# Graph network on one core: order of the first loads in layer 0 (keys, table portions, first strips, source numbers)

### What is the reference?

```python
h = relu(layernorm(x))                                   # 12500 nodes x 128
h = relu(h @ enc_w1.T + enc_b1) @ enc_w2.T + enc_b2
for w in conv_w:                                         # 5 layers
    m = h @ w
    agg = segment_sum(m[src], dst, num_segments=n_nodes) # 200000 edges, sorted by dst
    gi, gh = agg @ gru_wih.T + gru_bih, h @ gru_whh.T + gru_bhh
    r, z = sigmoid(ir + hr), sigmoid(iz + hz)            # the thirds of gi and gh
    n = tanh(i_n + r * h_n)
    h = (1 - z) * n + z * h
out = relu(relu(h) @ dec_w1.T + dec_b1) @ dec_w2.T + dec_b2
return x + sigmoid(out)
```

### What was edited?

In layer 0 SyncE stores the keys and loads the keys of the first two chunks before anything else, then the old state of the first chunk. The seven portions of the table, which were issued one after the other at that place (portion 0 ahead of the key loads), are now issued one at the end of each of the steps 4 to 10. `FIRST_STRIP` goes from 9 to 8, so strip units and the first loads of `raw` come one step earlier and the units are spread over one step more. VectorE puts the first source numbers into `src_stage` before it waits for the keys.

```diff
--- before.py
+++ after.py
@@ -69,7 +69,7 @@
 
 
 AHEAD, FRONT, LIGHT = 6, 12, 7
-FIRST_BUILT, FIRST_STRIP = 6, 9
+FIRST_BUILT, FIRST_STRIP, FIRST_PORTION = 6, 8, 4
 
 
 
@@ -687,14 +687,11 @@
                 sp.wait_ge(state_stored, 16 * CHUNKS)
                 sp.wait_ge(keys_out, KEY_BANKS)
                 sp.dma_start(keys, edge_keys).then_inc(keys_stored, 16)
-                load_portion(0, 0, LAST)
-                sp.wait_ge(key_cols_there, 1)
-                load_old(k.order[0], J, 0, None)
                 sp.wait_ge(keys_stored, 16)
                 load_keys(0)
                 load_keys(1)
-                for portion in range(1, PORTIONS):
-                    load_portion(0, portion, LAST)
+                sp.wait_ge(key_cols_there, 1)
+                load_old(k.order[0], J, 0, None)
                 def states_and_tables(step):
                     for chunk, t in k.active(step):
                         n, j = k.order.index(chunk), LAST_J if chunk == LAST else J
@@ -731,6 +728,8 @@
                             after_unit(n)
                         else:
                             after_set(n)
+                    if 0 <= step - FIRST_PORTION < PORTIONS:
+                        load_portion(0, step - FIRST_PORTION, LAST)
                     if step == FIRST_STRIP - 1:
                         load_piece(k, 0, 0)
                         load_piece(k, 0, 1)
@@ -1468,14 +1467,14 @@
                         if t == 4:
                             low_halves(n + CHUNKS, j, r_ps)
 
+                stage_src(c0 - 1, 1)
+                stage_src(c0, 0)
                 dve.wait_ge(keys_out, KEY_BANKS)
                 ops.tensor_copy(key_cols, h_old[0][:, 0:KEYS].bitcast(I32)).then_inc(key_cols_there, 1)
                 for cols in cols_ps:
                     ops.tensor_copy(cols, numbers[:, 0:ROWS].bitcast(F32)).then_inc(cols_there, 1)
                 dve.wait_ge(cols_there, len(cols_ps))
                 dve.wait_ge(key_cols_there, 1)
-                stage_src(c0 - 1, 1)
-                stage_src(c0, 0)
                 stage(k, c0 - 1)
                 select(k, c0 - 1, STEPS - 1)
                 select_next(k, c0 - 1, STEPS - 1, STEPS)
```

### What does the profiler show before the change?

One profiled execution on the slowest core, in us unless ns is written; L12 is line 12 of the kernel. 1 busy time (PEld: TensorE's weight loads), 2 busy tenths in 40 slices (PEclk: granted clock), 3 DMA queues, 4 the chain that ended last, 5 costly groups with the idle time before them and its releaser, 6 DMA issues.

```text
span 5248.5 us, 64565 instructions
## 1 busy us (share of the span) xinstructions
PE 4732.1 (90%) x21812; PEld 3572.8 (68%) x21812; DVE 2298.7 (44%) x5897; ACT 3621.0 (69%) x3295; POOL 3768.1 (72%) x3931
## 2 busy tenths in 40 slices
PE   4489999999899999988999999899999989999997
PEld 3256666666577777767777777677777767777775
DVE  7487777877523333332333333233333333333333
ACT  3367778777577777756777776667767757777773
POOL 2577777777577777776777777677777767777776
PEclk9799999999999999999999999999999999999998
DMA  5888888889877777787777778677777876777774
GB/s 188 264 239 257 257 254 266 260 242 271 273 216 227 223 224 220 228 275 223 220 226 218 222 227 287 213 220 228 220 223 224 266 240 212 216 213 217 215 220 142
DMA packets 698864, 1217.23 MB, mean 232 GB/s; under 512 B 272561, under 2 KB 427826, under 8 KB 698434
## 3 DMA queue, kind: packets, MB, share of 16 engines
q1 hardware_dynamic: 510512, 699.21, 43.7%
q0 software_dynamic: 187616, 512.28, 32.0%
q10 hardware_dynamic: 434, 1.81, 0.1%
HBM read 1025.00 MB, written 187.96 MB: 231 GB/s over the span
## 4 chain that ended last, share of the span: by engine, by line
POOL 44%; PE 26%; issue 16%; DMA 5%; ACT 4%; DVE 3%; SPq 1%; POOLq 0%; DVEq 0%; ACTq 0%
POOL messages L864 44%; PE four_ps L1781 12%; PE four_ps L1765 4%; PE agg_ps L1691 3%; ACT counts L1032 2%; DMA messages<-table,src_stage 2%; ACT room L1012 1%; DMA raw<-adjacency 1%; PE four_ps L1636 1%; SPq L653 1%; DMA adjacency<-room 1%; PE agg_ps L1698 1%; DMA h_old<-states 1%; PE r_ps L1728 0%; DVE gate_r L1222 0%
## 5 line engine op out<-in xcount | busy, mean ns | idle before, releaser
L864 POOL DMA_INDIRECT messages<-table,src_stage x3887 | 3734.3, 961 | 1396.3 <-issue 1160.3
L1032 ACT ACTIVATE counts<-raw 128x2048 fp32r<-128x2048 uint8 x1736 | 2840.1, 1691 | 578.6 <-PE four_ps L1781 425.8
L1781 PE MATMUL four_ps<-counts,parts 128*128 128x512 f32 x12152 | 3039.7, 405 | 76.3 <-ACT counts L1032 41.1
L1781 PEld LDWEIGHTS four_ps<-counts,parts 128*128 128x128 f32 x12152 | 2292.5, 190 | 650.0 <-issue 153.9
L1321 DVE TENSOR_TENSOR selection<-agg_ps,dst_stage 128x1024 fp32r<-128x1024 bf16 (+1 forms) x489 | 594.9, 1217 | 2223.6 <-PE agg_ps L1698 2222.6
L1691 PE MATMUL agg_ps<-messages,selection 128*128 128x256 f32 x3887 | 627.4, 306 | 241.2 <-DMA messages<-table,src_stage 240.7
L1691 PEld LDWEIGHTS agg_ps<-messages,selection 128*128 128x128 f32 x3887 | 532.9, 197 | 281.2 <-DMA messages<-table,src_stage 279.9
L1012 ACT ACTIVATE room<-four_ps 128x392 uint16<-128x392 f32 x832 | 362.1, 495 | 174.2 <-PE four_ps L1765 144.6
L1345 DVE TENSOR_REDUCE rows<-agg_ps 128x128 f32<-128x256 f32 x489 | 204.2, 418 | 278.4 <-PE agg_ps L1691 277.7
L972 ACT ACTIVATE gate_r<-r_ps,b_rz 128x512 f32<-128x512 f32 (+1 forms) x125 | 84.8, 678 | 316.1 <-PE r_ps L1711 279.4
L1698 PE MATMUL agg_ps<-place,rows 128*128 128x192 f32 x978 | 241.7, 329 | 15.6 <-DVE rows L1345 15.6
(11 more groups left out here) (196 smaller groups left out, 3207.7 us busy)
## 6 DMA issues: line engine op xcount, KB each, us to landing
raw<-adjacency SPq DMA_DIRECT2D x868, 448.0 KB, 4.2
adjacency<-room SPq DMA_DIRECT2D x104, 784.0 KB, 6.1
parts<-table SPq DMA_DIRECT2D x35, 1792.0 KB, 14.1
messages<-table,src_stage POOLq DMA_INDIRECT x3887
table<-table_stage SPq DMA_DIRECT2D x108, 512.0 KB, 5.8
h_old<-states SPq DMA_DIRECT2D x120, 256.0 KB
states<-h_new SPq DMA_DIRECT2D x108, 256.0 KB, 4.8
table<-room SPq DMA_DIRECT2D x12, 512.0 KB, 3.0
```

What stands on the lines that cost most here:

```text
L864: nc.gpsimd.indirect_dma_start(messages[:, slot, t, :, :].rearrange("p i f -> p (i f)").bitcast(F32), None, table[k.layer % 2], bass.Indir ...
L1032: nc.scalar.activation(to, raw[:, p % 2, :, a * EIGHTH:e * EIGHTH].rearrange("p q (k d) -> p k q d", d=EIGHTH), ACT.Copy).then_inc(expande ...
L1781: last = mm(strip_ps, parts[:, block, half, :], counts[:, 0 if k.first else p % 2, at, :], start=(p == 0 and at == 0 and half == 0), stop= ...
```

### How long did it take before?

| what | value |
|---|---|
| median of three runs | 5254.69 us (5254.56 to 5261.61) |
| time of the profiled execution | 5250.21 us |
| its span | 5248.5 us |
| PE, PEld, DVE, ACT, POOL busy | 4732.1, 3572.8, 2298.7, 3621.0, 3768.1 us |
| granted TensorE clock, mean of the span | 0.965 |
| share of the chain that ended last: POOL, PE, issue, DMA | 44%, 26%, 16%, 5% |
| gather by GpSimd, L864 | 3887 of 961 ns |
| portion load, L653 | 35 of 1792 KB |

### What happened to the run time?

Change in run time: +0.58%.

| | before | after |
|---|---|---|
| median of 8 runs, us | 5254.63 (5248.73 to 5261.61) | 5283.71 (5279.47 to 5293.82) |
| ratio after/before | | 1.0058, 95% interval 1.0047 to 1.0069 |
| profiled execution: time, span, us | 5250.21, 5248.5 | 5285.31, 5283.6 |
| PE busy, us; granted clock | 4732.1; 0.965 | 4748.8; 0.963 |

What follows compares the result with a forecast made beforehand. The prediction took layer 0's opening to be held by ScalarE's wait for a counts store behind the portions, on TensorE's path. Savings of 30 us less 13 given back made 17 us, so 5238 us, range 5222 to 5253.

Steps and rivals of the forecast that it cites:

- The wait of ScalarE for the first store of counts, about 25 us, goes: Opening of layer 0: ScalarE's 26.0 us wait for a store queued behind portions is removed, about 25 us on TensorE's path.
- The keys sooner, worth 2 or 3 us: Opening of layer 0: keys' store no longer shares engines with portion 0; one-hots some 8 us sooner, 2 or 3 count.
- A strip one step earlier fills a half empty step: about 3 us won: Layer 0: strips one step earlier fill a step where TensorE is busy 6.88 of 10 us; about 3 us gained.
- The portions over-fill steps 4 to 10, 6 us, and the first `raw` comes 5 us later: Layer 0: portions over-fill steps 4 to 10 by about 1 us each, 6 us; first raw load behind a portion, 5 more.
- TensorE meets gathers that have not landed, 2 us: Layer 0: TensorE, no longer 25 us behind GpSimd, meets gathers that have not landed; 2 us given back.
- The strongest way to the other side: Steps 4 to 10: portions delay gathers, stores, raw loads 7 us each, 49 against 30 saved, 5273 us; slower's chance 0.06.

### Why was the prediction wrong?

**The measured outcome.** The kernel got 29 us slower, and the cause is the start of the strips (the dense products of layer 0) at step 8 in place of 9. Alone on the kernel of before it cost 34.7 us (5289.56 against 5254.85 us), and taken back alone in the changed kernel it gave 33.6 us (5283.71 to 5250.15 us). It spreads the 280 units of the strips over 101 steps in place of 100 and so slides them against the steps: in some steps the load of a chunk's old state, from which TensorE computes the update, now stands in SyncE's queue behind a load of `raw` or a portion, where TensorE needs it at once. TensorE's waits for it rose from 3.9 to 21.6 us between 380 and 1350 us, and behind the two longest (4.53 us in step 42 and 6.13 us in step 101) pairs of matmuls took about 1.9 us in place of 1.02. On the kernel of before with the strips at step 8, issuing the old state at the start of its step gave back 22.7 of the 34.7 us, and 26.5 of the 27.1 us that its profiled execution gained between steps 11 and 111 lie in six of the eight steps in which one update ends and the next begins.

Between the forecast, 17 us faster, and the result, 29 us slower, lie 46 us. Some 37 of them are the strips (3 us of gain forecast, 33.6 us of loss measured), the other 9 are the rest of the change (14 us of gain forecast, 4.7 us measured, and that is not clear of the noise).

**"The wait of ScalarE for the first store of counts, about 25 us, goes": right.** The wait of 26.0 us fell to 3.3 us and step 2 begins 25.9 us earlier.

**"The keys sooner, worth 2 or 3 us": about right.** The first gathered sum begins at 182.0 us in place of 185.5, and step 0 3.8 us earlier. That is part of the 25.9 us, not on top of it. The reason given did not hold: the store of the keys took 8.15 us in place of 8.44 us although portion 0 was out of its way. What got shorter was the loading back of the first keys, and the first one-hots began at 183.4 us in place of 190.0, 6.5 us sooner where 8 were expected.

**"A strip one step earlier fills a half empty step: about 3 us won": this step failed.** It looked at step 8 alone, and through the row of 250 to 260 us, where step 8 lies at 297.9 to 305.2 us. Even there nothing was won: with this constant changed alone, step 8 took 19.2 us in place of 7.3, and step 11 began 2.2 us later. The same constant sets the pace of all later units and with it what stands next to what in the queue for 100 steps; in all it cost 33.6 to 38.8 us in the three arrangements of the portions that were run.

**"The portions over-fill steps 4 to 10, 6 us, and the first `raw` comes 5 us later": the mechanism held, the size was off.** From step 2 to step 11 before took 94.5 us, after 122.3 us: 27.8 us given back, where 11 were summed (24.3 us with the strips back at step 9). Part of it is in the sum itself: at 0.70 of 1.08 there is room for 3.5 us of transfer in 10 us, so a portion of about 5 us is 1.5 us too long, and seven of them some 10 us and not 6. The DMA engines, taken to be at 0.70 with room for a portion, were full (1.09 at 250 us, 1.10 at 280 us), and four portions had gone into the queue ahead of the first `raw`, the last of them directly in front. ScalarE waited 23.4 us for it, where with the portions all at the start and the same strips it waited 7.0 us. With portions at steps 4 to 10 and strips at step 9 the whole rest of the change is worth 4.7 us (5250.15 us; ratio 0.9991, with an interval from 0.9981 to 1.0001, so not clear of no change).

**"TensorE meets gathers that have not landed, 2 us": not the limit.** With portions at steps 0 to 6 and strips at step 9 a lead of 13.8 us at step 11 was still 11.6 us at step 111 and 14.8 us in the medians. Were the gathers the limit, it would have gone.

**The strongest way to the other side** was named as portions delaying everything, 49 us. The early steps did lose 27.8 us that way; the sign was turned by another term, which the prediction had booked as a gain.

**What stays open.** Of the 34.7 us, 22.7 us are shown to hang on the place of the old state's load. Of the 12.0 us by which that kernel is still above before, about 5.6 us are lost in step 101 (18.9 against 13.3 us), where a portion still stands in front of the old state; that this causes them is read from the queue and was not tested. The rest (strips that end within a step, 21.3 against 15.5 us of waits, and the three updates that move a step) was only argued. The old state was not issued first in the kernel of before itself; TensorE's waits for it there are 3.9 us in the same stretch, so little could be won. Nor was the new order of the keys and of the source numbers run alone.

The Trainium skill, in "DMA: Bandwidth & Descriptors", section "Queues, rings and completion order", says that on each DMA engine the descriptors of a queue are consumed in ring order. The trace is in keeping with it: the 256 KB old state landed 11.5 us after its issue with a portion of 1792 KB two transfers ahead, and 7.1 us after it behind a load of `raw`.

The Trainium skill, in "TensorE: Matmul & The Clock Gate", section "What's actually happening", names two clocks, 1.2 and 2.4 GHz. The trace agrees: after the idle 4.53 us the granted clock in 677 to 682 us is 0.50 and a pair of matmuls takes 1.91 us, in 683 to 687 us it is 1.00 and a pair takes 1.02 us.

### What carries over to other kernels?

A constant that spreads work over steps is not local: before changing it, list which transfers now stand in front of which in each queue, above all in steps where a load is used in the step that issues it. A queue that waits for a semaphore holds everything behind it (here the old state was issued 6.2 us into a step in place of 1.6 to 2.5), so a small load that is needed soon goes to the front of its step, ahead of prefetches that wait. And a large transfer taken out of a stall has to be carried somewhere: look for steps whose DMA share has room for all of its bytes and which end before the next latency-bound load. With the strips at step 9, portions in steps 4 to 10 left 2.4 us of a lead of 26.7 us, portions in steps 0 to 6 left 13.8 of 26.5 us.

### What was not expected of the hardware?

The windows of the changed kernel around step 42 (busy time, PEclk, DMA share, GB/s):

```profile
672.00:676.00 4.00, 0.46 (x3) 0.03 (x1) 0.91 (x4) 2.66 (x4) 3.03 (x4) 0.91 0.89 287
677.00:682.00 5.00, 5.00 (x6) 2.18 (x7) 0.00 (x0) 0.00 (x0) 0.00 (x0) 0.50 0.70 257
683.00:687.00 4.00, 4.00 (x21) 2.66 (x20) 1.32 (x2) 1.20 (x4) 1.40 (x2) 1.00 0.03 7
```

The wait for the late old state costs more than its length. In step 42 TensorE was idle for 4.53 us, and the three pairs of matmuls behind it took 5.19 us (677.00 to 682.19), where the same three take 2.57 us at full clock (675.25 to 677.82 in the kernel before): 2.6 us more at a granted clock of 0.50. The issue of a small transfer, 0.91 us in one step, took 6.51 us with a portion of 1792 KB two transfers in front, and what SyncE issued next had to wait for it. In the kernel that issues the old state first, with the portion directly in front, the issue took 2.83 us, but from issue to landing it was 11.7 us, against 11.5 us: the landing says what the portion costs, the length of the issue alone does not. The other loads of an old state between 380 and 1300 us of the changed kernel landed after 3.9 to 8.2 us.
